# Three orders changed in a transformer block: an abs-mean's steps, the last quantisation, two weight loads

## The edit

The generators for the abs-mean get three more steps: one between the store of the sums and their load back, two behind the load, and VectorE, ScalarE and GpSimd yield three times more to match. In the first loop of the kernel the slices of K and Q are loaded after the third x transpose, not after the second. In the feed-forward the quantisation of the last hidden block moves from the end of the gate and up stage to behind the first sum of the first pair of the down projection, its operands are made in another order around it, and those of the second pair move partly into the second pair's turn. TensorE's wait for the last block's products is split: the first two products wait for all tiles but the last.

```diff
@@ prep_sp
         e.dma_start(out=k.abs_sc[wi].rearrange("(p o) -> p o", o=1),
                     in_=p["acc"][:, 32:33]).then_inc(t["pout"], 16)
         yield
+        yield
         q.wait_ge(t["pout"], 16 * (wi + 1))
         e.dma_start(out=p["bc"], in_=k.abs_sc[wi].partition_broadcast(128)
                     ).then_inc(t["pin"], 16)
-        yield
-        yield
+        for step in range(4):
+            yield
@@ prep_act
-        for step in range(72):
+        for step in range(75):
             yield
@@ prep_dve
                         ).then_inc(t["pacc"], 1)
-        yield
-        yield
-        yield
+        for step in range(6):
+            yield
         q.wait_ge(t["pin"], 16 * (wi + 1))
@@ prep_pool
-        for step in range(37):
+        for step in range(40):
             yield
@@ attention, sync_body
-            if X == 1:
+            if X == 2:
                 load_slice(2)
                 load_slice(3)
@@ ffn, tensor, down
+            if p == 0:
+
+                q.wait_ge(t["silu"], OTILE * NT - 1)
+                q.wait_ge(t["hc"], OTILE * NT - 1)
             product(p, 3, a[:, 0:half], x)
             product(p, 4, b[:, half:], y)
+            q.wait_ge(t["silu"], OTILE * NT)
+            q.wait_ge(t["hc"], OTILE * NT)
...
-        q.wait_ge(t["silu"], OTILE * NT)
-        q.wait_ge(t["hc"], OTILE * NT)
         q.wait_ge(t["onf"], 4 * NU)
@@ ffn, vector, gate_up
-            quant(i)
+            if i < NT - 1:
+                quant(i)
@@ ffn, vector, down
             if p:
                 norm2_c(p - 1, 1)
+            if p == 0:
+                operand(0, 7)
+                operand(0, 6)
+                quant(NT - 1)
+            if p == 1:
+                for n in (2, 7, 6):
+                    operand(1, n)
...
             if p == 0:
-                for n in (1, 5, 2, 7, 6):
+                for n in (1, 5):
                     operand(1, n)
@@ ffn, vector, last block
-                gate_up(i, lambda: (operand(0, 1), operand(0, 5)))
-                for n in (2, 7, 6):
-                    operand(0, n)
+                gate_up(i, lambda: (operand(0, 1), operand(0, 5), operand(0, 2)))
```

## The program it belongs to

```python
def _weight_quant(w):
    scale = 1.0 / jnp.clip(jnp.mean(jnp.abs(w)), 1e-05)
    return jnp.clip(jnp.round(w * scale), -1.0, 1.0) / scale

def _act_quant(x):
    scale = 127.0 / jnp.clip(jnp.max(jnp.abs(x), axis=-1, keepdims=True), 1e-05)
    return jnp.clip(jnp.round(x * scale), -128.0, 127.0) / scale

def _bitlinear(x, w):
    return jnp.einsum('bsi,oi->bso', _act_quant(x), _weight_quant(w))

# attention: 16 heads of 64, causal, softmax(q k^T / 8) v, then Wr
x = _layernorm(x + _L0_attn_ref(x, Wq, Wk, Wv, Wr))
# feed-forward: 1024 -> 4096 -> 1024
x = _layernorm(x + _bitlinear(silu(_bitlinear(x, w_gate)) * _bitlinear(x, w_up), w_down))
```

## Where the time went without the edit

| what | value |
|---|---|
| median of 3 runs | 3804.45 us (3802.59 to 3910.39) |
| profiled execution | 3807.32 us, span of its slowest core 3805.8 us |
| spans of the 8 cores | 3776.4 to 3805.8 us |
| TensorE busy (PE) | 3748.5 us, 98% |
| VectorE busy (DVE) | 2398.6 us, 63% |
| ScalarE busy (ACT) | 1413.3 us, 37% |
| chain that ended last | PE 96%, DVE 2%, issue 1%, SPq 1%, DMA 1%, ACT 1% |
| L731 (product with V) | 2560 matmuls, 623.1 us busy |
| L1251 (down projection, operands) | 1280 matmuls, 280.9 us busy |

### Its profile

One profiled execution on the slowest core, in us unless ns is written; L12 is line 12 of the kernel. 1 busy time (PEld: TensorE's weight loads), 2 busy tenths in 40 slices (PEclk: granted clock), 3 DMA queues, 4 the chain that ended last, 5 costly groups with the idle time before them and its releaser, 6 DMA issues.

```text
span 3805.8 us, 59513 instructions; the slowest of 8 cores (3776.4 to 3805.8 us)
## 1 busy us (share of the span) xinstructions
PE 3748.5 (98%) x21248; PEld 1689.6 (44%) x21248; DVE 2398.6 (63%) x3374; ACT 1413.3 (37%) x1970; POOL 258.9 (7%) x228
## 2 busy tenths in 40 slices
PE   7999999999999999999999999999999999999999
PEld 4445444444444444444443344444444444444444
DVE  4444676665655488747876766666666655566665
ACT  4455444444545634464444632222222222211111
POOL 0000111110000022101221100000000000000000
PEclk9999999999999999999999999999999999999999
DMA  9222434430362367644661445455545454465553
GB/s 204 74 86 82 83 77 96 88 76 31 84 136 91 124 125 147 129 146 116 130 121 41 139 109 117 106 128 106 128 106 117 110 123 119 111 173 176 176 172 128
DMA packets 635090, 440.44 MB, mean 116 GB/s; under 512 B 512176, under 2 KB 574128, under 8 KB 625968
## 3 DMA queue, kind: packets, MB, share of 16 engines
q1 hardware_dynamic: 634800, 436.65, 47.6%
HBM read 250.97 MB, written 101.71 MB: 93 GB/s over the span
## 4 chain that ended last, share of the span: by engine, by line
PE 96%; DVE 2%; issue 1%; SPq 1%; DMA 1%; ACT 1%; POOL 0%; DVEq 0%; ACTq 0%; POOLq 0%
PE psum L1237 23%; PE psum L687 17%; PE psum L731 15%; PE psum L706 11%; PE psum L1251 10%; PE psum L670 9%; PE psum L1220 8%; PE psum L743 1%; PE psum L1204 1%; SPq L584 1%; DMA xs<-x 1%; PE psum L716 0%; DVE rs L922 0%; DVE acc L916 0%; DVE aop L1537 0%
## 5 line engine op out<-in xcount | busy, mean ns | idle before, releaser
L916 DVE TENSOR_TENSOR acc<-acc,p 128x1024 f32<-128x1024 f32 x512 | 643.9, 1258 | 317.9 <-ACT p L840 219.4
L731 PE MATMUL psum<-p,vbuf 128*64 128x512 f32 x2560 | 623.1, 608 | 15.3 <-DVE rs L926 15.3
L840 ACT ACTIVATE p<-psum,negC 128x1024 f32<-128x1024 f32 x448 | 478.1, 1111 | 159.8 <-PE psum L706 111.6
L1319 ACT ACTIVATE gts<-psum,columns 128x512 f32<-128x512 f32 x256 | 175.9, 687 | 834.6 <-PE psum L1237 830.0
L1237 PE MATMUL psum<-wu,xqT 128*128 128x512 fp8e4 x2048 | 483.8, 379 | 0.2 <-DVE h L1473 0.2
L1237 PE MATMUL psum<-wg,xqT 128*128 128x512 fp8e4 x2048 | 483.8, 379 | 0.0
L706 PE MATMUL psum<-q,k 64*128 64x512 bf16 x3840 | 478.1, 378 | 0.2
L1473 DVE TENSOR_TENSOR h<-psum,gts 128x512 f32<-128x512 f32 x256 | 176.8, 691 | 338.9 <-PE psum L1237 333.9
L670 PE MATMUL psum<-wv,XT 128*128 128x256 bf16 x3072 | 357.3, 276 | 24.1 <-DMA XT<-xl 20.6
L670 PEld LDWEIGHTS psum<-wv,XT 128*128 128x128 bf16 x3072 | 300.3, 99 | 104.4 <-issue 57.0
L687 PE MATMUL psum<-XT,wk 128*128 128x512 bf16 x1536 | 343.0, 380 | 1.9 <-DVE wk L883 1.9
(11 more groups left out here) (116 smaller groups left out, 3060.2 us busy)
## 6 DMA issues: line engine op xcount, KB each, us to landing
pw<-Wg SPq DMA_DIRECT2D x64, 512.0 KB, 4.0
pw<-Wu SPq DMA_DIRECT2D x64, 512.0 KB, 4.4
pw<-Wd SPq DMA_DIRECT2D x64, 512.0 KB, 4.1
hqT_sc<-hqT SPq DMA_DIRECT2D x32, 1024.0 KB, 6.1
xs<-x SPq DMA_DIRECT2D x32, 512.0 KB, 4.7
z<-x SPq DMA_DIRECT2D x32, 512.0 KB, 7.7
y_sc<-z SPq DMA_DIRECT2D x32, 512.0 KB, 3.0
hqa<-hqT_sc SPq DMA_DIRECT2D x16, 1024.0 KB, 6.5
```

What stands on the lines that cost most here:

```text
L731: ins = eng.matmul(k.bank[4 + n % 2][hp, :], vbuf[(u // 2) % 2][:, col:col + 64], ring[T % RING][:, h * 512:(h + 1) * 512], start=kc == 0, ...
L840: eng.activation(ring[T % RING], both, AF.Exp, bias=k.negC, scale=0.125).then_inc(t["exp"], 1)
L916: eng.tensor_tensor(a, a, ring[T % RING], ALU.add).then_inc(t["acc"], 1)
L1319: eng.activation(gts[:, (ot % 2) * 512:(ot % 2 + 1) * 512], k.bank[2 * (ot % 2)], AF.Silu, scale=cg[:, i:i + 1]).then_inc(t["silu"], 1)
```

## Forecast, written ahead of the run

TensorE is busy for 3748.5 of 3805.8 us, so only its remaining waits can be won. Terms of -17, -5 and 0 us sum to -22 us, giving 3782 us, range 3772 to 3800.

## Timing with the edit

New time over old: 0.9962, so close to no change.

The changed kernel takes 3789.71 us, the median of 6 runs (3788.74 to 3791.78, mean 3789.90). The kernel before took 3802.59 to 3807.70 us in four of its 6 runs, 3804.36 on the mean, 14.5 us more. The ratio is 0.9962, 95% interval [0.9947, 0.9977]: faster by 0.4%. The profiled execution took 3789.29 us, with a span of 3787.8 us on its slowest core, core 1; before, the slowest was core 5.

What follows compares the result with a forecast made beforehand.

Steps and rivals of the forecast that it cites:

- The abs-mean: Waits for the normalised block `rs` at L926: 15.3 us plus about 3 for restarts, minus a rest, giving -17 us.
- The rest: Part of the `rs` wait left over: three more steps, about 10 us or more, should cover nearly all of it.
- The start of the down projection: Quantisation and operands moved behind the first sum delay second sum and seventh product by about half a microsecond; -5 us.
- The later slices of K and Q: At the start, transposes come sooner but K's first block waits for slices and fourth x block; 0, give or take 2.
- The sum: Whole kernel: all terms together -22 us, to 3782 us, 0.6% less.

## Afterwards

### Why the prediction was right, and where it was too large

**The main cause** of the 0.4% is the three more steps for the abs-mean. Before, VectorE stood up to 26.3 us per core for the abs-mean's way through DRAM, for two of the three weights (those whose preparation goes two steps per group; the first goes one step per group, and VectorE did not wait for it). Exponentials' sums and the normalised block queued up behind it, and TensorE waited up to 15.9 us in all for it and then ran at half clock for some microseconds (a granted clock of 0.52 behind one such wait). After, VectorE does not wait there on any core, and TensorE's wait for the normalised block is 1.4 us on all. With plain copies for the transposes, the steps alone took 16.0 us off the slowest core, and the whole change 15.2. The steps alone with the transposes left in were not run.

**The abs-mean.** The prediction put this at -17 us: 15.3 of waits, 3 of restarts, less a rest. On the slowest cores the stage changed by -15.6 us. The mechanism was right. The rest was sized too small: the later steps put passes of weight preparation ahead of K's weight split at the heads of units, and waits for it went from 1.9 to 4.1 us, with 1.6 us more for ScalarE's copies of sums. With the preparation kept out of each unit's last group, and plain copies, the waits for K's split fell from 4.6 to 7.2 us to 1.7 to 2.8 us, and this stage took 3.5 us less on the mean of the cores. The prediction also read one core, the slowest, and on the mean of the eight this stage gained only 9.2 us. It happened to be the right one to read, because the time is that of the slowest core: a core that had stood only 11.4 us for the abs-mean was faster before the change (3776.4 us) than any core is after it.

**The start of the down projection** was put at -5 us, and this is the step that failed. Moving the quantisation behind the first sum was said to delay "the second sum and the seventh product" by half a microsecond. In the first pair that is what happened: TensorE paused 0.26 us there, and the pair, with the wait before it, is 5.0 us shorter (29.6 to 24.6 us). But the prediction followed VectorE and not the transfer queue. The quantised block's transpose, with its store and two loads behind it, now went out 8.4 us ahead of the second pair's first product (3402.61 and 3411.01 us), where it had been 19.7 us (3413.21 and 3432.94), and so right ahead of the loads for the third pair. The later of these was issued 3.0 us behind the second pair's first product, where it had been 0.6 us, and landed 13.0 us after its issue, where it had been 9.4; VectorE stood 3.30 us for it in front of the second pair's second sum, TensorE waited 3.63 us, and 32 matmuls behind it took 1.7 us more than in the first pair. What was left of the two pairs is -0.9 us on the slowest cores, -1.1 on the mean. With plain copies, which free the queue sooner, the same order gained 4.4 us on the slowest core and the wait was at most 1.0 us; with the whole change and the last copy made twice, and nothing else added, the wait came back with 3.3 to 5.3 us. So the size of 5 us was right for VectorE's part, and the queue took it back. That the transpose does by the same way what the second copy does is read from the trace; the changed kernel with its loads reordered was not run.

**The later slices of K and Q** were put at 0, give or take 2, with a wait that mostly moves. It moved: 6.1 us for a transpose became 10.7 us for V's copies, which ScalarE makes only after it has split the two late slices. A later wait for such a copy, 3.5 us, went, and by the second block of K the slowest core of after is 1.3 us ahead of the slowest of before (63.73 against 64.99 us), the mean of the cores 0.6 us. That is within the scatter of the cores, so the 0 held. The prediction had the wait pass on to K's first block; it stayed at the third block of V, now for ScalarE's order. With plain copies the later slices cost some 3 us there (59.6 against 56.4 us on the mean). With transposes they were not run alone; ahead of this point they are all that the change moves.

**The sum** was -22 us; the timed runs differ by 14.5 us on the mean and the profiled executions by 18.0. The direction and the order of the terms held; against the profiles the down projection fell short by 4.1 us and the abs-mean by 1.4, and the start gave 1.3 more.

### What to carry to other kernels

Where engines keep step by counts and one fetches a small value through DRAM, give the fetch as many steps as its slowest core needs, read from all cores: the metric takes the slowest. Shifted steps land elsewhere, so look at what they then stand in front of; the first work of the next stage is the place to keep free. When a piece of work is moved behind something, move along in thought all that it sends to the queue: its transfers come later too, and what stands behind them in program order may be wanted first.

### What the runs showed of the hardware

A store of 512 bytes to DRAM, one float32 from each of 128 partitions, took from 12.2 to 14.9 us from issue to landing on one core (core 0, before) and 7.3 to 10.2 us on another (core 6), while the broadcast of it back took 5.4 to 6.8 us on both. On core 1 it was the broadcast that was slow, 11.2 to 14.6 us. Together they tell the cores apart: from the store's issue to VectorE's reduction of the broadcast, the last of the three weights took 13.2 us on core 6, 14.4 on core 7 and 19.2 to 22.4 on the other six.

The Trainium skill, page "DMA: Bandwidth & Descriptors", section "Anatomy of one DMA — SWDGE (gpsimd) path", gives about 2.0 us of fixed cost for a transfer issued from GpSimd. No run here issues one that way: these were issued from SyncE beside streams of 512 KB loads, and took three to seven times as long, so for them the measurement decides.

After the waits of 6.44 us before and 3.63 us after, TensorE went on for some microseconds at the lower of its two clocks, 1.2 GHz: the granted clock was 0.52 in the 6.1 us behind the first (1749.9 to 1756 us, core 5), nearly all of it at that level, and 0.62 in the 4.5 us behind the second (core 1), which holds some of the higher level, 2.4 GHz, and 1.00 in the next 4 us of each.
